# Four message-passing layers over a graph: a dense pass whose linear part moves to TensorE, and four moves of slots and copies

**Profiler page.** One profiled execution on the slowest core, in us unless ns is written; L12 is line 12 of the kernel. 1 busy time (PEld: TensorE's weight loads), 2 busy tenths in 40 slices (PEclk: granted clock), 3 DMA queues, 4 the chain that ended last, 5 costly groups with the idle time before them and its releaser, 6 DMA issues.

```text
span 2539.1 us, 12770 instructions
## 1 busy us (share of the span) xinstructions
PE 569.3 (22%) x2848; PEld 483.9 (19%) x2848; DVE 1933.7 (76%) x2740; ACT 639.2 (25%) x1134; POOL 1782.9 (70%) x1768
## 2 busy tenths in 40 slices
PE   3800000006897474532320000015200000000000
PEld 1300000006787364431220000015200000000000
DVE  5889999997888776554475299974699999988881
ACT  4910022213344322111113123231212223321110
POOL 4777777776677767737777766677777765637776
PEclk9955555556656576655555555555555555555555
DMA  4169588822544332200004334442223222110000
GB/s 138 21 224 322 173 316 332 302 82 95 167 159 148 108 91 59 62 14 17 16 13 172 101 113 156 135 127 73 62 63 93 77 70 90 59 37 17 17 17 15
DMA packets 110178, 276.19 MB, mean 109 GB/s; under 512 B 38521, under 2 KB 63427, under 8 KB 109971
## 3 DMA queue, kind: packets, MB, share of 16 engines
q1 hardware_dynamic: 46371, 196.46, 21.2%
q0 software_dynamic: 56448, 44.23, 9.1%
q10 hardware_dynamic: 7280, 34.67, 3.7%
HBM read 142.41 MB, written 138.17 MB: 111 GB/s over the span
## 4 chain that ended last, share of the span: by engine, by line
DVE 46%; POOL 22%; issue 9%; PE 9%; ACT 7%; DMA 5%; SPq 1%; ACTq 0%; DVEq 0%; POOLq 0%
POOL out L515 8%; POOL x_table L515 7%; POOL ring L460 7%; PE PS L914 5%; DVE PS L1360 5%; DVE du L1363 5%; DVE var L1369 4%; DMA din<-in_xaux 3%; DVE do L1380 3%; PE PS L900 3%; DVE sumb L1288 3%; ACT GX L663 2%; DVE du L1595 2%; DVE PS L1598 2%; DVE du L1602 2%
## 5 line engine op out<-in xcount | busy, mean ns | idle before, releaser
L606 ACT ACTIVATE sq<-du 128x1344 f32<-128x1344 f32 x129 | 169.6, 1322 | 543.7 <-DVE du L1363 520.3
L515 POOL DMA_INDIRECT x_table<-sumb,put x196 | 213.6, 1090 | 96.6 <-issue 59.4
L503 POOL DMA_INDIRECT ring<-h_by_src,zs x196 | 203.9, 1041 | 101.5 <-issue 58.5
L473 POOL DMA_INDIRECT XD<-in_xaux,srcI x196 | 202.6, 1034 | 86.1 <-issue 59.4
L515 POOL DMA_INDIRECT out<-sumb,put x196 | 192.8, 984 | 96.5 <-issue 61.7
L460 POOL DMA_INDIRECT ring<-x_with_degree,srcI x196 | 201.5, 1028 | 80.6 <-issue 65.4
L515 POOL DMA_INDIRECT x_with_degree<-sumb,put x196 | 193.9, 989 | 82.4 <-issue 57.6
L460 POOL DMA_INDIRECT ring<-edge_records,dstI x196 | 186.0, 949 | 85.7 <-issue 58.5
L473 POOL DMA_INDIRECT XD<-x_table,srcI x196 | 196.5, 1003 | 59.7 <-issue 59.7
L473 POOL DMA_INDIRECT XD<-xa_table,dstI x196 | 191.7, 978 | 59.8 <-issue 59.4
L883 PE MATMUL PS<-ident,tail 128*49 128x128 f32 x10 | 4.3, 434 | 889.4 <-DVEq L1062 889.4
(11 more groups left out here) (273 smaller groups left out, 2518.1 us busy)
## 6 DMA issues: line engine op xcount, KB each, us to landing
din<-in_xaux SPq DMA_DIRECT2D x56, 728.0 KB, 5.7
xa_table<-din SPq DMA_DIRECT2D x28, 728.0 KB, 4.7
x_table<-GX SPq DMA_DIRECT2D x28, 686.0 KB, 3.1
x_with_degree<-GX SPq DMA_DIRECT2D x28, 686.0 KB, 4.6
din<-x_table SPq DMA_DIRECT2D x28, 686.0 KB, 5.5
x_table<-do SPq DMA_DIRECT2D x28, 672.0 KB, 3.1
din<-x_table SPq DMA_DIRECT2D x28, 672.0 KB, 4.1
out<-do SPq DMA_DIRECT2D x28, 672.0 KB, 3.1
```

What stands on the lines that cost most here:

```text
L473: pool.indirect_dma_start(XD[:, t, 0:w], None, table, bass.IndirectOffsetOnAxis(ap=of[:, t:t + 1], axis=0)).then_inc(rows[c].sem, rows[c]. ...
L503: pool.indirect_dma_start(ring4[:, c % 4, t, :], None, H2, bass.IndirectOffsetOnAxis(ap=of[:, c * H + t:c * H + t + 1], axis=0), bounds_ch ...
L515: pool.indirect_dma_start(table, bass.IndirectOffsetOnAxis(ap=put[:, c * H + t:c * H + t + 1], axis=0), rows_of[:, h, t, :], None, bounds_ ...
L606: nc.scalar.activation(sq[:, h, :, :], u, ACT.Square).then_inc(S["squared"], 1)
```

**Starting point.**

| | before |
|---|---|
| time, median of 3 (us) | 2543.61 (2542.85 to 2547.12) |
| profiled execution: time, span (us) | 2541.06, 2539.1 |
| VectorE, GpSimd, ScalarE, TensorE busy (us) | 1933.7, 1782.9, 639.2, 569.3 |
| mean granted TensorE clock | 0.555 |
| chain that ended last | VectorE 46%, GpSimd 22%, issue 9%, TensorE 9%, ScalarE 7%, DMA 5% |
| 35 to 120 us (histogram): VectorE, ScalarE, TensorE busy | 68.03, 80.13, 65.89; clock 1.00 |
| 890 to 1210 us (MLP, messages): VectorE, GpSimd, TensorE busy | 182.79, 209.78, 152.91; clock 0.63 |
| 1440 to 1703 us (records): VectorE, GpSimd busy | 235.08, 179.78; clock 0.50 |
| 1794 to 1990 us (source): VectorE, GpSimd busy | 175.56, 150.00; clock 0.50 |
| 1990 to 2204 us (last edge stage, with pairs): VectorE, GpSimd busy | 198.41, 133.46; clock 0.50 |

**Task.**

```python
x = _layernorm(x + _L0_gnn_ref(x, edge_attr_48, src, dst, eps))      # relu(x[src] + e), segment sum
x = _layernorm(x + _L1_gnn_ref(x, src, dst, W1, b1))                 # degree-scaled, @ W.T + b, relu
x = _layernorm(x + _L2_gnn_ref(x, edge_index, W2, b2))               # the same by row, @ W.T + b, relu
x = _layernorm(x + _L3_gnn_ref(x, edge_index, edge_attr_40, ...))    # gated messages, then:

def _L3_gnn_ref(h, ...):
    ...
    msg = gate * h[dst] * (cw * mj)[:, None]
    agg = jax.ops.segment_sum(msg, src, num_segments=N)
    agg = agg / jnp.clip(tot, 1e-08, None)[:, None]
    x = h + agg
    mu = jnp.mean(x, axis=-1, keepdims=True)
    var = jnp.mean(jnp.square(x - mu), axis=-1, keepdims=True)
    return (x - mu) / jnp.sqrt(var + LN_EPS) * gamma + beta
```

**Patch.** The last dense pass (`dense_pair` on each engine): the scaling by gamma, beta and the centring behind them go into one matrix `w3` that is made once; TensorE transposes the block with the column of roots beside it (98 tall), multiplies by `w3`, and VectorE scales the product per row and adds the centred input. The second mean is no longer taken. The 14 pairs are laid 7, 5 and 2 over the three stages instead of 6, 4 and 4. The gather of x1 has four slots. ScalarE's stage copies 2 and 3 are made before the second pass and copy n + 4 at the start of its iteration n. The histogram has four times four slots, so that a group of four columns waits once.

```diff
-REC_PAIRS, SRC_PAIRS, LAST_PAIRS = 6, (2, 3, 4, 5), 4
+REC_PAIRS, SRC_PAIRS, LAST_PAIRS = (0, 1, 2, 3, 4, 5, 6), (1, 2, 3, 4, 5), (2, 4)
-AT_START = {0: 2, 1: 3, 2: 4, 3: 5, 4: 6, 5: 7, 8: 11}
-AT_END = {5: 8, 6: 9, 7: 10, 8: 12, 9: 13}
+AT_START = {n: n + 4 for n in range(10)}
...
 # GpSimd
-            gather(Y1, YW, srcI)
+            def gather_x1(of):
+                filled = views("y_fill0", "y_fill1", "y_fill2", "y_fill3")
+                for c in range(CE // H):
+                    if c >= 4:
+                        pool.wait_ge(S["ring_free"], c - 3)
+                    for t in range(H):
+                        pool.indirect_dma_start(
+                            ring4y[:, c % 4, t, :], None, Y1,
+                            bass.IndirectOffsetOnAxis(ap=of[:, c * H + t:c * H + t + 1], axis=0)
+                                ).then_inc(filled[c % 4].sem, filled[c % 4].add())
...
 # ScalarE
-                if i == 0:
-                    to_stage1(0)
-                    to_stage1(1)
+                for c in {0: (0, 1), 4: (2,), 6: (3,)}.get(i, ()):
+                    to_stage1(c)
...
             for q in range(CE // 4):
-                a = (q + 1) % 2
-                if q >= 2:
-                    act.wait_ge(S["counted"], 4 * q)
+                a, b = q % 2, q % 4
+                if q >= 4:
+                    act.wait_ge(S["counted"], q + 1)
...
             def dense_pair():
-                squares(pair)
+                squares([(h, vt[:, h, :, 0:D]) for h in range(2)])
                 for h in range(2):
                     act.wait_ge(var_ready.sem, var_ready.up())
                     nc.scalar.activation(std[:, h, :], ..., ACT.Sqrt, ...)
-                    nc.scalar.activation(std2[:, h, :], var[:, h, :], ACT.Sqrt, bias=eps2[:, 0:1],
+                    nc.scalar.activation(vt[:, h, :, D], var[:, h, :], ACT.Sqrt, bias=eps2[:, 0:1],
                                          scale=(1.0 + EPS) / D).then_inc(own.sem, own.add())
                     act.wait_ge(own.sem, own.now())
                     act.sem_inc(S["std_ready"], 1)
-                norm(pair)
+                    act.sem_inc(S["fin_ready"], 1)
+                for h in range(2):
+                    evacuate(tall=98)
+                squares(pair)
+                for h in range(2):
+                    act.wait_ge(var_ready.sem, var_ready.up())
+                    nc.scalar.activation(std[:, h, :], var[:, h, :], ACT.Sqrt, scale=1.0 / D).then_inc(S["std_ready"], 1)
...
 # TensorE
+            def finals(first, pairs):
+                for n in range(2 * first, 2 * (first + pairs)):
+                    rows_of = vt[:, n % 2, :, :].rearrange("p c d -> p (c d)")
+                    pe.wait_ge(fin_ready.sem, fin_ready.up())
+                    def turn(g):
+                        for j in range(2 if g == 3 else 4):
+                            at = 2 * (4 * g + j) * YW
+                            last = T.transpose(psT[g % 2][0:98, j * P:(j + 1) * P], rows_of[:, at:at + 98], ident[:, :])
+                        last.then_inc(S["trans"], 1)
+                    turn(0)
+                    turn(1)
+                    for g in range(4):
+                        pe.wait_ge(hT_ready.sem, hT_ready.up())
+                        pe.wait_ge(mm_used.sem, mm_used.up() - 1)
+                        for j in range(2 if g == 3 else 4):
+                            last = T.matmul(psF[(4 * n + g) % 3][:, j * 96:(j + 1) * 96], hT[0:98, g % 2, j * P:(j + 1) * P],
+                                            w3[:, :], start=True, stop=True)
+                        last.then_inc(S["mm"], 1)
+                        if g < 2:
+                            turn(g + 2)
...
 # VectorE, dense_pair: first sum, squares' reduction and reciprocal as before, then
-                for h in range(2):
-                    V.tensor_tensor(DU[h], DU[h], along(srsP[:, h, :]), ALU.mult)...
-                for h in range(2):
-                    V.tensor_tensor(factorP[:, h, :, :], along(sr2[:, h, :]), down(gammaP), ALU.mult)...
-                for h in range(2):
-                    V.scalar_tensor_tensor(DU[h], factorP[:, h, :, :], 1.0, DU[h], ALU.add, ALU.mult)...
-                for h in range(2):
-                    V.tensor_tensor(DU[h], DU[h], down(betaP), ALU.add)...
-                norm(pair, stores=True)
+                for h in range(2):
+                    def scale(g):
+                        bank, cols = part(g)
+                        dve.wait_ge(mm.sem, mm.up())
+                        V.tensor_tensor(bank, bank, along(sr2[:, h, cols]), ALU.mult)...
+                    def add(g):
+                        bank, cols = part(g)
+                        V.tensor_tensor(DU[h][:, cols, :], bank, vt[:, h, cols, 0:D], ALU.add)...
+                    scale(0)
+                    for g in range(1, 4):
+                        scale(g)
+                        add(g - 1)
+                    add(3)
+                    dve.wait_ge(mm_used.sem, mm_used.now())
+                    dve.sem_inc(S["centered"], 1)
+                for h in range(2):
+                    dve.wait_ge(squared.sem, squared.up())
+                    one(V.tensor_reduce(var[:, h, :], sq[:, h, :, :], X, ALU.add))
+                    V.tensor_tensor(var[:, h, :], var[:, h, :], mu[:, h, :], ALU.add).then_inc(S["var_ready"], 1)
+                ... reciprocal of std, then one multiplication per half into DO, and the store
...
 # VectorE, histogram
-                for t in range(R):
-                    g = t % 4
-                    dve.wait_ge(counted.sem, counted.up())
-                    V.tensor_scalar(ohc[:, g, :], iota[:, :], colf[:, bass.ds(i * R + t, 1)], None, ALU.is_equal
+            for q in range(CE // 4):
+                dve.wait_ge(counted.sem, counted.up())
+                for g in range(4):
+                    V.tensor_scalar(ohc[:, q % 4, g, :], iota[:, :], colf[:, 4 * q + g:4 * q + g + 1], None, ALU.is_equal
```

More of the change, by code:

```diff
@@ L177, in bass_gnn @@
         psgn = sb("psgn", [P, 8])
-        std2 = sb("std2", [P, 2, R])
+        w3 = sb("w3", [98, 96])
+        gcol = sb("gcol", [98, 1])
+        rsum = sb("rsum", [98, 2])
         sr2 = sb("sr2", [P, 2, R])
@@ L191, in bass_gnn @@
         iota = gflat[:, 0:CN // 2].bitcast(I16)
[L192 to L195, removed]
+        ohc = gflat[:, 3700:3700 + 8 * CN].bitcast(BF16).rearrange("p (a h c) -> p a h c", a=4, h=4)
+        ohp = gflat[:, 912:912 + 8 * P].bitcast(BF16).rearrange("p (a h c) -> p a h c", a=4, h=4)
+        away = gflat[:, 400:400 + 4 * P].bitcast(BF16).rearrange("p (a h c) -> p a h c", a=2, h=4)
+        lane = gflat[:, 3000:3000 + P]
         minus = gflat[:, 2000:2000 + CE]
@@ L201, in bass_gnn @@
         adT = gflat[0:G, 6200:6200 + G]
+        vt = gflat[:, 6000:6000 + 2 * R * YW].rearrange("p (h c d) -> p h c d", h=2, d=YW)
         do1 = gflat[:, 3000:3000 + 2 * R * YW].rearrange("p (h c d) -> p h c d", h=2, d=YW)
@@ L226, in bass_gnn @@
             "p (h c d) -> p h c d", h=4, d=D)
+        ring4y = ring[:, :, :, :].rearrange("p h c w -> p (h c w)")[:, 0:4 * H * YW].rearrange(
+            "p (h c d) -> p h c d", h=4, d=YW)
         back = gflat[:, 0:2 * H * RW].rearrange("p (h c w) -> p h c w", h=2, w=RW)
@@ L235, in bass_gnn @@
         t0P = psS[:, 0:CE]
-        rbcP, gammaP, betaP = (psS[:, CE + k * D:CE + (k + 1) * D] for k in range(3))
+        rbcP = psG[:, 180:180 + D]
+        psF = [psC, psO0, psS]
         carryP = psG[:, 384 - D:384]
         W = D * (H + 1)
-        maskC, maskT = (PS[:, at:at + W].rearrange("p (d c) -> p d c", d=D) for at in (4 * 512, 0))
-        factorP = PS[:, W:W + 2 * R * D].rearrange("p (h c d) -> p h c d", h=2, d=D)
+        maskC, maskT = (PS[:, at:at + W].rearrange("p (d c) -> p d c", d=D) for at in (4 * 512, 2 * 512))
         halfP = PS[:, W:W + H * D].rearrange("p (c d) -> p c d", d=D)
@@ L342, in _ @@
             sp.dma_start(pos2, A["pos"]).then_inc(S["srt_in"], 16)
+            sp.wait_ge(S["w1c"], 5)
+            for a in range(2):
+                of, to = slice(a * YW, a * YW + D), slice(a * D, (a + 1) * D)
+                sp.dma_start(w3[of, to], A["ident"][0:D, 0:D]).then_inc(S["fin_in"], 16)
+                sp.dma_start(w3[a * YW + D:a * YW + D + 1, to], A["beta"]).then_inc(S["fin_in"], 16)
+                sp.dma_start(gcol[of, :], A["gamma"].rearrange("o d -> d o"), allow_slow_non_contiguous=True
+                             ).then_inc(S["fin_in"], 16)
             ld, st = views("ld0", "ld1"), views("st0", "st1")
@@ L475, in gather_in_place @@
                                 ).then_inc(rows[c].sem, rows[c].add())
-            def gather(table, w, of, first=0, **skip):
-                for c in range(first, CE // H):
-                    gather_turn(table, w, of, c, **skip)
-                for h in range(2):
-                    pool.wait_ge(fill[h].sem, fill[h].now())
+            def gather_x1(of):
```

(139 more changed lines are left out.)

10 lines of the change are left out of this document (3 added, 7 removed).

**Effect.** Run time went down by 1.7%.

The changed kernel takes 2499.65 us (median of 8 runs, 2494.77 to 2510.22) against 2544.38 us before (median of 8, 2542.85 to 2549.8): a ratio of 0.9827, 95% interval 0.981 to 0.9844, so about 44 us or 1.7% faster. Its profiled execution took 2501.51 us with a span of 2499.6.

The account below looks back on a forecast made before the run. Bounds: GpSimd's indirect transfers to about 1,100 us, VectorE's dense pairs in the records and source stages, VectorE and h2's gather nearly level in the last edge stage. 2543.6 - 30 - 3 - 8 = about 2503 us, range 2468 to 2525.

Parts of the forecast that it names:

- its first term: From first normalisation to about 1,100 us: four gather slots and earlier stage copies take a net 30 us off.
- the split: Scatter and gather of x1: 25 us off from copies ahead; four slots end the gather near 1,065, not 1,099.
- The cost that the prediction named: Copy of group 4 must wait for group 2's scatter, delaying pass 2 and the MLP by about 10 us.
- The forecast end of the gather: Gather of x1 with four slots: should finish near 1,065 us, where the kernel before implies 1,099.
- The dense pair: Last dense pass: 32 us per pair against 32.6, each of 14 about 0.7 us shorter, hardly any gain.
- half clock throughout: TensorE in the dense pair: 9.2 us per block, two blocks 18.4, the pair 32 us.
- full clock throughout: TensorE in the dense pair: a pair near 23 us, kernel near 2430 us; no separate chance given.
- The distribution: wrong sign: Two of the last stage's pairs moved forward: 4 to 10 us off in all there, 8 in the sum.
- the danger: Gather of h2: its four slots stand full until the source stage ends; no separate size given.
- The histogram: 0 instead of 2 to 3 us: Histogram: 2 to 3 us off only, as ScalarE is busy 80 of 85 us there; 3 in the sum.
- The strongest way to a slower kernel: Dense pairs of 37 us or more from TensorE's chain: over 60 us lost, about 2570 us; slower 0.04.

**Why the time came out near the forecast, and which steps were wrong.**

The forecast was 2503 us and the kernel took 2499.65. The sum was near, but only its first term was of about the right size; the others missed in both directions and cancelled. That the total came out 3 us from the measured time is in good part luck.

**Main cause.** The 44 us have two sources of like size, and a loss. Four slots for the gather of x1 together with earlier stage copies are worth about 25 to 30 us (alone on the kernel before: 2516.56 us, ratio 0.9882). The new dense pass, with its linear part on TensorE, is worth 31 us with the pairs at 7, 5, 2 (2530.95 to 2499.65) and 35 us at 6, 4, 4 (2516.56 to 2482.01, on two chips; 33 by the ratios). The distribution 7, 5, 2 takes 14 to 18 us back. Of the new pass, nearly all is TensorE's clock rising inside 11 of the 14 pairs, about 3 us each: 33 us as an estimate, against the 31 measured. The three pairs in which it stayed low took 32.4 to 32.7 us, where the old ones of the records and last edge stages took 32.6 to 32.9.

**The slots and copies: right in size, wrong in the split.** The change fills the staging buffers of x1's scatter earlier (the copies) and gives the gather behind it four ring slots instead of two. The prediction put 30 us on this stretch and took 25 of them for GpSimd's standstill in the scatter, which the copies remove. The first scatter of layer 2 did come 24.6 us sooner. The scatter ended 18.7 us sooner, with its waits for copies gone but a new pause of 4.79 us before an instruction at 692.67, for which the profile shows no cause. But with the copies alone the kernel took 2551.68 us against 2542.93, slower: the two-slot gather then waited 24.79, 8.44 and 13.58 us for slots that the second pass and the MLP set free, and those came later. With the slots alone it took 2529.65 us against 2547.44. A queue that starts sooner gains nothing while what frees its slots comes no sooner. On top of the four slots the copies brought 13 us on the kernel before and 10 in the changed one. The cost that the prediction named was there: the copy of group 4 waited for the scatter of group 2 and held up the second pass. ScalarE's timeline in the changed kernel:

```profile
592.85 0.38 ACT L642 ACTIVATE hT<-PS 97x256 f32<-97x256 f32 x1 [1.48 <-PE PS L910]
600.85 0.77 ACT L701 ACTIVATE sumb<-XD 128x672 f32<-128x672 f32 x1 [7.62 <-DMA x_with_degree<-sumb,put]
```

The MLP's first masked product ran at 908.95 us instead of 898.02: 10.9 us later, where 10 were forecast. The forecast end of the gather, 1,065 us, was 9 us early (1074.49): it stood still for 12.80 us before group 6, and its last eight groups took 19.3 us each (from 919.74 to 1074.49), where the first three had taken 17.4 each (from 800.32 to 852.50).

**The dense pair: the term that was too small.** The prediction worked out 32 us per pair against 32.6, "hardly any gain", with both blocks on TensorE at half clock. That is close for three pairs of the trace (32.4 to 32.7 us). In the other 11 the granted clock rose from 0.50 to its full level during the second block, which then took 6.1 to 6.8 us instead of 9.2, and the pair took 29.4 to 30.5. The prediction knew only two cases, half clock throughout or full clock throughout. For the second it gave 23 us a pair and about 2430 us, which its own terms do not add up to: 14 pairs at 9.6 us less come to about 2376, and it does not say what would hold back the rest. The truth was a clock that rises in the middle of each burst and is down again at the next. The section "HAM oscillation — how this bites in real kernels" of the Trainium skill's page "TensorE: Matmul & The Clock Gate" describes bursts with waits between them: the clock falls in each wait, so every burst begins at the lower level. The trace agrees: TensorE had been idle for 21.9 to 83.3 us before each of the 14 bursts, and each had a granted clock of 0.50 over its first 9 us. The shorter pair took the records stage from a period of 40.6 us to 37.5, and its gather from 271.4 us to 256.0 (1680.99 - 1409.64 and 1640.22 - 1384.17), while the stage took one more pair. That is 15.4 us, half of what the new pass is worth with this distribution; the other half came from the source stage: with its five pairs shorter, h2's gather stood still for 45.7 us where it had stood still for 60.4 with the old pass and the same distribution.

What bounds the middle of the pair now is TensorE with its hand-overs, and not VectorE's work. This is the chain that ended last in the changed kernel, part of the pair at 1424.17 (start, length, what):

```profile
1431.06 0.61 ACT hT L642
1431.71 2.03 PE PS L1047 x8
1433.73 0.85 PE PS L1038 x4
1434.59 1.65 PE PS L1047 x8
1436.24 0.43 PE PS L1038 x2
1436.67 2.51 PE PS L1047 x12
1439.17 1.71 PE PS L1038 x8
```

TensorE is on it from 1431.71 to 1444.39, and VectorE's multiplications and additions in that time lie beside it. So VectorE was relieved of 148.5 us, about 10.6 us per pair, and a pair got about 3 us shorter.

**The distribution: wrong sign.** The prediction said 4 to 10 us off "in all there" for moving two of the last stage's pairs forward. It had seen the danger, the four full ring slots of h2's gather while the source stage lasts, and weighed it too lightly, because it took a small saving at the end of the records stage as enough. With 6, 4, 4 instead of 7, 5, 2 the changed kernel takes 2482.01 us instead of 2499.65. Here is the wait, and what it does at the end of that stage, in the timelines of GpSimd and VectorE of the changed kernel:

```profile
2015.59 0.99 POOL L519 DMA_INDIRECT ring<-h_by_src,zs  x1 [45.74 <-ACTq L853]
...
2130.11 0.86 DVE L1733 TENSOR_TENSOR du<-ring,GX 128x672 f32<-128x672 f32 x1 [9.56 <-DMA ring<-h_by_src,zs]
...
2205.41 0.86 DVE L1733 TENSOR_TENSOR du<-ring,GX 128x672 f32<-128x672 f32 x1 [8.28 <-DMA ring<-h_by_src,zs]
```

The gather fetched four groups, stood still for 45.7 us until the source stage was over, and then needed 188 us for the other ten (2015.59 to 2203.94). Two pairs in between are too little work to cover that, and VectorE waited 9.6 and 8.3 us for rows that could have been fetched. Those 17.8 us are near the 17.6 by which 6, 4, 4 is faster in the medians; in that run's trace VectorE had no such wait. With the old pass the same move cost 14 us, and VectorE waited 15.4 us for these rows. The two traces of the new pass are only 11.0 us apart, but the one with 6, 4, 4 is of its slowest execution and has five pairs at the lower clock instead of three.

**The histogram: 0 instead of 2 to 3 us.** The prediction had the right bound, ScalarE, and still put a small gain on it. From 35 to 120 us ScalarE is busy 81.14 of 85 us in the changed kernel and was busy 80.13 before. VectorE's last comparison ended at 124.31 us instead of 128.73, and it then waited 5.82 us for the last sum instead of 1.32; the next step came at 139.58 us instead of 139.41.

**The sum, mended.** 25 us up to the records stage (30 forecast), 0 from the histogram (3 forecast), and 15 in the rest (8 forecast), which is about 31 from the pass less about 16 for the distribution: 40 us, which is the difference of the two spans (39.5; that of the medians is 44.7). The strongest way to a slower kernel, a pair of 37 us or more, did not come; no pair took over 32.7 us.

Left open: why three pairs kept the lower clock and 11 did not. With the pairs at 6, 4, 4 it was five of 14, in other places, and in one pair the clock rose already in the first block (28.0 us); with the copies put back it was two of 14, the same places as the first two of these three. The instructions of a pair are the same everywhere, so it is not the pair's own work alone; nor is it the length of the wait before, which was 26.05, 24.18 and 58.02 us for those three and between 21.9 and 83.3 for the others, with 24.18 among them too. That the rise makes up nearly all of the pass's gain is worked out from these pairs; no run held the clock down. Open too is what the copies are worth exactly: two traces with four slots and without the copies end x1's gather at 1081.84 and 1088.06 us, four with both at 1071.25 to 1077.50.

**What to carry to other kernels.**

Before a producer is started sooner, look at what frees its buffers: a wait that disappears from the trace in front of a queue comes back behind it if the consumer keeps its time, and here it came back larger. When filler work is spread over stages, weigh it by the queue that it must cover in each: a gather with four slots stops as soon as the stage ahead of its consumer grows, and the time that it stood still is paid at the end. When work goes from a busy engine to an idle one, cost the hand-over as a chain, with the idle engine's clock at what its rows grant after a wait, and not the work that was removed; and price the case in between, a clock that rises before the burst is over.

**What was not expected of the hardware.**

TensorE's clock rose in the middle of a burst that it had begun at 0.50: 11 of 14 bursts of two blocks reached the full level within their second block (0.92 on average from 1440 to 1446 us), eight matmuls of 98x96 going from 2.03 to 1.24 us, and each time it was back at 0.50 when the next burst began. Pairs of the same instructions therefore took either 29.4 to 30.5 or 32.4 to 32.7 us.
